# Routing of a second expert layer: four groups of one batch instead of three groups

**Profiler page.** How to read it: one execution, slowest core, us unless ns; L and a number is a source line. 1 busy time by engine, 2 the same in 40 slices (tenths; PEclk the granted TensorE clock), 3 DMA queues, 4 the chain that set the end, 5 groups by cost and what they waited for, 6 DMA issues and landing times.

```text
span 716.1 us, 13853 instructions
## 1 busy us (share of the span) xinstructions
PE 552.6 (77%) x3796; PEld 357.0 (50%) x3797; DVE 414.2 (58%) x1232; ACT 295.5 (41%) x797; POOL 361.6 (51%) x567
## 2 busy tenths in 40 slices
PE   0866628999999988998859996458788777489990
PEld 0423213555554445454549886135445555288880
DVE  5566764667768667767545553356456663345543
ACT  1577724444444333532325554125324314245550
POOL 6255656566665665764444556122214166635561
PEclk9989958999999999999989999569869695989995
DMA  8999100000000000000012221300000001122226
GB/s 290 382 378 379 68 1 1 1 1 1 1 2 1 8 12 8 13 9 16 31 44 76 80 74 54 115 0 2 1 1 1 2 31 41 49 68 80 75 63 187
DMA packets 40357, 47.42 MB, mean 66 GB/s; under 512 B 4464, under 2 KB 27632, under 8 KB 40048
## 3 DMA queue, kind: packets, MB, share of 16 engines
q1 hardware_dynamic: 35696, 37.30, 15.9%
q0 software_dynamic: 4608, 9.48, 3.9%
HBM read 16.16 MB, written 30.60 MB: 65 GB/s over the span
## 4 chain that ended last, share of the span: by engine, by line
PE 48%; DVE 12%; issue 11%; POOL 8%; POOLq 8%; ACT 6%; DMA 3%; DVEq 2%; SPq 1%; ACTq 0%
PE bank L1222 12%; PE bank L799 8%; PE bank L1230 5%; ACT probs L875 4%; PE bank L788 3%; POOL slot_rows L462 3%; PE bank L811 2%; PE bank L1584 2%; PE bank L821 2%; PE bank L1214 2%; PE bank L1568 2%; POOL probs L907 1%; POOLq L668 1%; POOLq L911 1%; PE bank L1597 1%
## 5 line engine op out<-in xcount | busy, mean ns | idle before, releaser
L875 ACT ACTIVATE probs<-bank 128x512 f32<-128x512 f32 (+1 forms) x192 | 87.1, 528 | 135.1 <-PE bank L788 133.0
L1143 POOL DMA_INDIRECT results<-big,homes x80 | 76.4, 955 | 76.3 <-ACT big L1285 75.7
L907 POOL TENSOR_SCALAR_AFFINE_SELECT probs<-probs 128x128 f32<-128x128 f32 (+1 forms) x192 | 60.7, 340 | 68.4 <-ACT probs L875 68.1
L1222 PE MATMUL bank<-big,probs 128*128 128x128 f32 x640 | 93.5, 291 | 1.4
L799 PE MATMUL bank<-probs,big 128*64 128x256 f32 (+3 forms) x512 | 86.0, 459 | 11.1 <-POOL probs L907 11.0
L1222 PEld LDWEIGHTS bank<-big,probs 128*128 128x128 f32 x640 | 80.6, 198 | 10.9 <-issue 6.7
L912 POOL TENSOR_TENSOR first_two<-probs 128x384 f32<-128x384 f32 x64 | 64.2, 1002 | 17.2 <-issue 15.3
L1277 ACT ACTIVATE big<-bank 128x256 f32<-128x256 f32 x80 | 30.7, 383 | 70.5 <-PE bank L1222 70.0
L799 PEld LDWEIGHTS bank<-probs,big 128*64 128x64 f32 x512 | 31.7, 138 | 46.0 <-issue 25.2
L1304 DVE COPY homes<-big 128x1 int32 (+1 forms) x80 | 12.3, 154 | 68.7 <-PE bank L1214 68.7
L1517 POOL TENSOR_SCALAR_AFFINE_SELECT big<-big 128x512 f32<-128x512 f32 x32 | 20.0, 650 | 61.5 <-ACT big L1695 61.4
(11 more groups left out here) (233 smaller groups left out, 1094.9 us busy)
## 6 DMA issues: line engine op xcount, KB each, us to landing
slot_rows<-blank SPq DMA_DIRECT2D x2, 9804.0 KB, 43.8
big<-slot_rows SPq DMA_DIRECT2D x80, 64.5 KB
qks<-results SPq DMA_DIRECT2D x16, 256.0 KB, 4.5
wff<-in_ffn_in SPq DMA_DIRECT2D x1, 2304.0 KB, 13.0
results<-big,homes POOLq DMA_INDIRECT x80
wfo<-in_ffn_out SPq DMA_DIRECT2D x1, 1152.0 KB, 13.3
x<-in_x_in SPq DMA_DIRECT2D x4, 256.0 KB, 3.6
out<-x SPq DMA_DIRECT2D x4, 256.0 KB, 2.7
```

The costliest lines, as they stand in the source:

```text
L875: se.activation(probs[:, g, 512 * c:512 * c + WIDTH[c]], SB[c][:, 0:WIDTH[c]], ACT.Exp).then_inc(S["expd"], 1)
L907: last = ge.affine_select(out=blk, in_=blk, compare_op=ALU.is_ge, fill=0.0, base=0, pattern=[[0, n], [1, P]] if n > 1 else [[1, P]], chann ...
L1143: nc.gpsimd.indirect_dma_start(yg[f][:, :], bass.IndirectOffsetOnAxis(homes[:, j:j + 1], 0), ys[:, j % NB, :], None).then_inc(stored_y[j % ...
L1222: last = te.matmul(MID[k][:, c * P:(c + 1) * P], wst[:, k, c * P:(c + 1) * P], xT[:, k, :], start=True, stop=True)
```

**Old kernel.**

- profiled execution, time: 717.96 us
- its span: 716.1 us
- TensorE matmul busy: 552.6 us (77%)
- TensorE weight loads busy: 357.0 us (50%)
- VectorE busy: 414.2 us (58%)
- GpSimd busy: 361.6 us (51%)
- ScalarE busy: 295.5 us (41%)
- chain that ended last: TensorE, GpSimd: 48%, 8% and 8% in its queue
- line 462, scatters of gated rows of the second layer: 32 of 964 ns

**Task.**

```python
scores_aE = x_aD @ router_DE                       # 2048 tokens, 8 experts
topv_aK, topi_aK = jax.lax.top_k(scores_aE, 2)
gates = sigmoid(scores of the two, -inf elsewhere)
routed = x_aD[None] * gates[:, :, None]
h = silu(routed @ w_in_eDF) * (routed @ w_swiglu_eDF)
out = (silu(x @ w_in_shared.T) * (x @ w_swiglu.T)) @ w_out_shared.T + sum_e(h @ w_out_eFD)
x = x + retention(layernorm(x))                    # block 3
x = x + out(layernorm(x))                          # block 4, the second expert layer
```

**Patch.** The second layer is routed in four groups, one for each batch. In the last batch of the retention the scores, counts and slots of batch 0, the normalising and transposing of batch 1 and the statistics of batch 2 stand a tile earlier. GpSimd issues the first four scatters of batch 0 right after the retention's loop and then those of each batch in turn. The shared expert's pieces and the routing of batches 1 to 3 are interleaved in another order on TensorE, ScalarE and VectorE. Ahead of the gates' first operation stands a drain. For the first expert layer the order stays what it was.

```diff
-        GROUPS = [((0,), (1,), (2,), (3,)), ((0,), (1, 2), (3,))]
+        GROUPS = [tuple((b,) for b in range(B))] * 2
...
             act.wait_ge(S["picked"], sum(len(GROUPS[e]) for e in range(f)) + q + 1)
+            se.drain()
@@ meet_pe @@
-            shared_mid_pe(pe, f, 1, 1)
-            if f == 1:
-                route_count_pe(pe, 1, 1, SMALL)
-                route_score_pe(pe, 1, 3, SMALL)
-            shared_mid_pe(pe, f, 2, 0)
-            shared_down_pe(pe, f, 1)
-            route_count_pe(pe, f, len(GROUPS[f]) - 1, SMALL)
-            shared_mid_pe(pe, f, 2, 1)
-            shared_mid_pe(pe, f, 3, 0)
-            shared_down_pe(pe, f, 2)
-            shared_mid_pe(pe, f, 3, 1)
-            shared_down_pe(pe, f, 3)
+            shared_down_pe(pe, 1, 0)
+            shared_mid_pe(pe, 1, 1, 0)
+            route_turn_pe(pe, 1, 3, TURN_B)
+            shared_mid_pe(pe, 1, 1, 1)
+            route_count_pe(pe, 1, 2, SMALL)
+            route_score_pe(pe, 1, 3, SMALL)
+            shared_down_pe(pe, 1, 1)
+            shared_mid_pe(pe, 1, 2, 0)
+            shared_mid_pe(pe, 1, 2, 1)
+            route_count_pe(pe, 1, 3, SMALL)
+            shared_down_pe(pe, 1, 2)
+            shared_mid_pe(pe, 1, 3, 0)
+            shared_mid_pe(pe, 1, 3, 1)
+            shared_down_pe(pe, 1, 3)
@@ meet_act @@
-            shared_silu_act(act, f, 1, 1)
-            if f == 1:
-                route_counted_act(act, 1, 1, SMALL)
-                route_gates_act(act, 1, 1)
-                route_rows_act(act, 1, 1, range(2 * TT))
-                route_scored_act(act, 1, 2, SMALL)
-            shared_silu_act(act, f, 2, 0)
...
+                shared_silu_act(act, 1, 1, 0)
+                route_turned_act(act, 1, 3, TURN_B)
+                shared_silu_act(act, 1, 1, 1)
+                route_counted_act(act, 1, 2, SMALL)
+                route_gates_act(act, 1, 2)
+                route_scored_act(act, 1, 3, SMALL)
+                route_rows_act(act, 1, 2, range(TT))
+                shared_silu_act(act, 1, 2, 0)
+                shared_silu_act(act, 1, 2, 1)
+            route_counted_act(act, f, 3, SMALL)
+            route_gates_act(act, f, 3)
+            route_rows_act(act, f, 3, range(TT))
@@ meet_dve @@
+                route_pick_dve(1, 2, 0)
+                route_normalise_dve(1, 3)
+                shared_hide_dve(1, 1, 0)
+                route_pick_dve(1, 2, 1)
+                shared_add_dve(1, 0)
+                shared_hide_dve(1, 1, 1)
+                route_slots_dve(1, 2)
+                route_pick_dve(1, 3)
+                shared_hide_dve(1, 2, 0)
+                shared_add_dve(1, 1)
+                shared_hide_dve(1, 2, 1)
+                route_slots_dve(1, 3)
@@ retain_dve @@
-                    if final and t == 2:
-                        route_pick_dve(1, 0)
-                    elif final and t == 3:
-                        route_slots_dve(1, 0)
...
+                    if final and t == 1:
+                        route_normalise_dve(1, 1)
                     if not first:
                         r_norm_dve(dve, b - 1, o_, t)
...
-                    if b >= 2:
-                        if t == 0:
-                            route_stats_dve(1, b - 2)
-                        elif t == 2:
-                            route_normalise_dve(1, b - 2)
+                    if b >= 2 and t == 0:
+                        route_stats_dve(1, b - 2)
+                    elif b == 2 and t == 2:
+                        route_normalise_dve(1, 0)
+                    elif final and t == 1:
+                        route_pick_dve(1, 0)
+                    elif final and t == 2:
+                        route_slots_dve(1, 0)
+                    elif final and t == 3:
+                        ve.drain()
+                        route_stats_dve(1, 2)
@@ retain_dve @@
             r_norm_dve(dve, B - 1, 1, 0)
-            route_stats_dve(1, 2)
+            route_pick_dve(1, 1, 0)
             r_norm_dve(dve, B - 1, 1, 1)
+            route_normalise_dve(1, 2)
             r_norm_dve(dve, B - 1, 1, 2)
-            route_normalise_dve(1, 2)
+            route_pick_dve(1, 1, 1)
             r_norm_dve(dve, B - 1, 1, 3)
             shared_hide_dve(1, 0, 0)
             shared_hide_dve(1, 0, 1)
+            route_slots_dve(1, 1)
             r_add_dve(dve, B - 1, 1)
             ve.drain()
             route_stats_dve(1, 3)
-            route_normalise_dve(1, 3)
-            shared_add_dve(1, 0)
-            route_pick_dve(1, 1)
@@ retain_pool @@
+            scatter_pool(pool, 1, 0, range(TT))
             route_power_pool(pool, 1, 2)
             affine(B - 1)
-            scatter_pool(pool, 1, 0, range(TT))
+            scatter_pool(pool, 1, 0, range(TT, 2 * TT))
             route_power_pool(pool, 1, 3)
-            scatter_pool(pool, 1, 0, range(TT, 2 * TT))
-            scatter_pool(pool, 1, 1, range(4 * TT))
-            scatter_pool(pool, 1, 2, range(2 * TT))
+            for q in range(1, B):
+                scatter_pool(pool, 1, q, range(2 * TT))
@@ retain_pe @@
+                    if final and t == 1:
+                        route_score_pe(pe, 1, 0, TURN_B)
+                    elif final and t == 2:
+                        pe.wait_ge(S["x_copied"], B + 2)
+                        route_count_pe(pe, 1, 0, TURN_B)
                     r_average_pe(pe, te, b, n, t)
...
                         elif t == 1:
-                            route_score_pe(pe, 1, 0, TURN_B)
+                            pe.wait_ge(S["sc_out"], len(GROUPS[0]) + 1)
+                            route_turn_pe(pe, 1, 1, TURN_B)
                         elif t == 2:
-                            route_count_pe(pe, 1, 0, TURN_B)
-                        else:
-                            pe.wait_ge(S["cnt_out"], len(GROUPS[0]) + 1)
-                            route_turn_pe(pe, 1, 1, TURN_B)
+                            route_score_pe(pe, 1, 1, TURN_B)
@@ retain_pe @@
-            route_score_pe(pe, 1, 1, SMALL)
+            pe.wait_ge(S["sc_out"], len(GROUPS[0]) + 2)
             route_turn_pe(pe, 1, 2, TURN_B)
             r_out_pe(pe, te, B - 1, 1)
+            route_count_pe(pe, 1, 1, SMALL)
             route_score_pe(pe, 1, 2, SMALL)
             pe.wait_ge(S["r_added"], B)
-            shared_down_pe(pe, 1, 0)
-            shared_mid_pe(pe, 1, 1, 0)
-            route_turn_pe(pe, 1, 3, TURN_B)
@@ retain_act @@
                     elif t == 1:
                         route_scored_act(act, 1, 0, TURN_B)
+                        route_turned_act(act, 1, 1, TURN_B)
                     elif t == 2:
+                        route_counted_act(act, 1, 0, TURN_B)
                         route_gates_act(act, 1, 0)
-                        route_rows_act(act, 1, 0, range(TT))
+                        route_scored_act(act, 1, 1, TURN_B)
+                        route_rows_act(act, 1, 0, range(2))
                     else:
-                        route_counted_act(act, 1, 0, TURN_B)
-                        route_turned_act(act, 1, 1, TURN_B)
+                        route_rows_act(act, 1, 0, range(2, TT))
@@ retain_act @@
             route_turned_act(act, 1, 2, TURN_B)
-            route_scored_act(act, 1, 1, SMALL)
-            shared_silu_act(act, 1, 1, 0)
-            route_turned_act(act, 1, 3, TURN_B)
+            route_counted_act(act, 1, 1, SMALL)
+            route_gates_act(act, 1, 1)
+            route_scored_act(act, 1, 2, SMALL)
+            route_rows_act(act, 1, 1, range(TT))
```

More of the change, by code:

```diff
@@ L1076, in meet_pe @@
                 shared_down_pe(pe, 0, 0)
-            shared_mid_pe(pe, f, 1, 1)
-            if f == 1:
-                route_count_pe(pe, 1, 1, SMALL)
-                route_score_pe(pe, 1, 3, SMALL)
-            shared_mid_pe(pe, f, 2, 0)
-            shared_down_pe(pe, f, 1)
-            route_count_pe(pe, f, len(GROUPS[f]) - 1, SMALL)
-            shared_mid_pe(pe, f, 2, 1)
-            shared_mid_pe(pe, f, 3, 0)
-            shared_down_pe(pe, f, 2)
-            shared_mid_pe(pe, f, 3, 1)
-            shared_down_pe(pe, f, 3)
+                shared_mid_pe(pe, 0, 1, 1)
+                shared_mid_pe(pe, 0, 2, 0)
+                shared_down_pe(pe, 0, 1)
+                route_count_pe(pe, 0, 3, SMALL)
+                shared_mid_pe(pe, 0, 2, 1)
+                shared_mid_pe(pe, 0, 3, 0)
+                shared_down_pe(pe, 0, 2)
+                shared_mid_pe(pe, 0, 3, 1)
+                shared_down_pe(pe, 0, 3)
+                return
+            shared_down_pe(pe, 1, 0)
[12 more added lines that the diff above has]
+            shared_down_pe(pe, 1, 3)
         def meet_act(act, f):
-            final = len(GROUPS[f]) - 1
             if f == 0:
@@ L1099, in meet_act @@
                 route_scored_act(act, 0, 3, SMALL)
-            shared_silu_act(act, f, 1, 1)
-            if f == 1:
-                route_counted_act(act, 1, 1, SMALL)
-                route_gates_act(act, 1, 1)
```

(25 more changed lines are left out.)

**Forecast.** GpSimd's 32 scatters were taken to set the second expert layer's start; 5 to 6 us gained from the removed pause, less about 1 us for the last count, gave about -4.5 us: 713.9 us, range 708.5 to 720.

**After the run.** New time over old: 0.9899, so faster.

The kernel after took 710.96 us, the median of four runs (707.41 to 713.59), against 719.03 us before (the three runs named above and a fourth): a ratio of 0.9899 with a 95% interval of 0.9861 to 0.9937. Its profiled execution took 713.17 us, with a span of 711.3 us against 716.1.

What follows compares the result with a forecast made beforehand.

Steps and rivals of the forecast that it cites:

- The bound: At the second expert layer's start: GpSimd's 32 scatters, 1.26 us apart, about 40 us, set the end; only pauses can be won.
- The transpose at 629.22 us: On TensorE after the last scatter, which starts at 623.29 and lands 2.27 us later: taken as the first unit transpose.
- The start of batch 1: GpSimd's scatters of batch 1, after the last batch's layernorm power: estimated to start near 588.5 us instead of 594.26.
- the split: Second layer's routing: batch 1 gets its slots alone, without the joint count with batch 2, which removes GpSimd's pause.
- the early scatters: On GpSimd: four scatters of batch 0 run before the last group norm; no separate size was given.
- the split's pause: GpSimd's idle of 6.37 us after batch 0's eight scatters, waiting for the joint count of batches 1 and 2; removed.
- The cost of the late add: On VectorE: pick (4.3 us) and count and slots (about 3) delay the last residual add and statistics some 7 us.
- A pause of about 1 us for the last count: On TensorE: the last batch's count stands behind one shared down projection and two shared input blocks; can cost about 1 us.
- slow case: TensorE stays slow, last count near 611, batch 3's scatters start after 614: about 721 us; slower by over 1% 0.11.
- The forecast sum of 4.5 us: Whole kernel: 5 to 6 us gained at the scatters, less a pause of about 1 us; about -4.5 us.
- Within 1%: Whole kernel's time: a change of at most 1%, chance 0.62; faster by over 1% had 0.27.

**Why the prediction was right, and where it was not.**

**The main cause.** The second layer's units start when the last of 32 scatters has landed, and GpSimd issues them one by one, 1.26 us apart. The gain is that GpSimd is done with batch 0's eight before the last batch's layernorm power comes, and that the rest no longer wait for a joint count of two batches; each pays only with the other. Counted from one mark, GpSimd's power for batch 1's statistics in the retention's last batch, the last scatter starts 73.38 us after it in the kernel before and 67.80 in the kernel after, 5.58 us less. With GpSimd's new order alone (four scatters of batch 0 right after the retention's loop, the other four ahead of the last power) it is 73.68 (time ratio 1.0, interval 0.9973 to 1.0027), with the batches routed one by one but GpSimd's order of before 72.84 (ratio 0.9971, interval 0.9943 to 0.9999). The change as a whole has a ratio of 0.9899, interval 0.9861 to 0.9937. That is about 7.3 us, with an interval from 4.5 to 10.0 that holds what the trace shows.

**The bound was right.** The forecast said that GpSimd's scatters set the end and that only pauses could be won. After the change the first unit transpose on TensorE starts 72.61 us after the mark instead of 78.24, and from there to the end of the span it is 88.4 us against 88.0: the units kept their work, and nothing was given back behind them. The transpose at 629.22 us that the forecast called the first is the second; the first starts at 628.15, which changes nothing in its sum.

**The start of batch 1 was right.** It was forecast near 588.5 us and came at 588.92. The idle of 6.37 us ahead of batches 1 and 2 did vanish. The last residual add was forecast 7 us later and came 6.35 us later from the mark (34.58 against 28.23). That sum was partly luck. The forecast took 4.3 us for the pick and about 3 for count and slots. In the trace the shared products ahead of the add end 30.38 us after the mark instead of 28.17, so what stands ahead of them, the pick above all, cost 2.2 us; the add follows them 4.2 us later instead of 0.1, so count and slots cost 4.1. The two misses nearly cancel. The forecast named both the split and the early scatters, but it credited the gain to the split's pause; that was too simple. With the split and GpSimd's order of before, batch 1 starts only 0.64 us earlier than before, because GpSimd, which waited 3.48 us for the last batch's power halfway through batch 0, is still scattering batch 0.

**The cost of the late add was read wrongly.** The forecast treated the delayed add as what sets batch 1's start and so as a price on the path. With the add and the last batch's statistics put ahead of batch 1's slots, the last batch's power moved 3.0 us earlier, but the last scatter only 0.26 (some 0.9 without a slower TensorE clock in that one execution, an estimate), and the time was 712.7 us, no gain over 710.96. Batch 1's gated rows and, for batch 2, TensorE's shared pieces end almost together with that power. So the add was one of two nearly equal paths, and taking its delay away pays next to nothing by itself.

**A pause of about 1 us for the last count did not come.** TensorE's last count began at 605.08 us, well before the 611 that the forecast named for its slow case, and batch 3's first scatter started at 609.20, one regular step behind batch 2's last. It was close: batch 3's gating began at 607.35, and where a scatter had to wait for gated rows (with the add put first) it started about 1.5 us after their gating began, so by this estimate batch 3 was ready only some 0.35 us before its turn. The forecast sum of 4.5 us was short by this pause. The same 16 matmuls of a shared down projection did take 3.73 and 3.76 us in two places and 2.05 in two others, but of the two shared input blocks ahead of the last count, only the first ran slow (1.92 and 1.40 us against 1.02 and 1.02). The granted clock was 0.50 from 585.6 to 589.2 us, where the first of them ran, and 1.00 from 606.6 to 608.7, where the third did: 1.2 and 2.4 GHz. The Trainium skill, in "TensorE: Matmul & The Clock Gate", part 1 (the HAM clock gate), names these two rates; the trace agrees, with 3.73 us at one and 2.05 at the other for the same work.

**The size and the chances.** Forecast was 713.9 us, measured 710.96, inside the range of 708.5 to 720. "Within 1%" was called the likeliest, at 0.62, and the ratio of 0.9899 fell just beyond it. The term that was too small is the gain at the last scatter: 4.5 us forecast, 5.58 in the trace. The slow case was also priced too high: 721 us for a last batch that starts after 614, while before the change, in an execution of 717.96 us, its eight scatters already start at 614.46.

**What stays open.** GpSimd's new order holds two moves that no run takes apart: the first four scatters right after the retention's loop, and the second four ahead of the last batch's power. With the batches routed one by one and GpSimd's order of before, the fourth scatter starts at 579.50 us, then GpSimd idles 3.48 us for that power, and batch 1 starts at 590.30. Had the second four filled that wait, 1.26 us apart, and the power of 1.04 us followed them, batch 1 would have started near 586.8, an estimate. So about 3.5 of the 5.1 us by which batch 1 starts earlier in the whole change than in that run (38.61 us after the mark against 43.71) may come from the place of the power, and only the rest from the early start.

That routing pieces stand a tile earlier inside the retention was not tried alone. Batch 0's slots came 12.74 us after the mark (563.05 less 550.31) instead of 15.64, yet with the tile order of before and GpSimd's new order the first scatter started 15.96 us after it, and 17.24 in the change: there the slots were in time and the gated rows held it. So this move is not what brought the early start; whether it helps batch 1 is not shown.

**What to carry to other kernels.**

When one engine issues a fixed row of equal pieces, count its first start and its pauses, not its busy time; an earlier start is worth nothing while a later piece waits for something else, and an earlier piece is worth nothing while the queue is still full. Look for the pair of moves, and test each alone. Before pricing a delay, see what ends next behind it: here the next path stood less than 1 us away.

**What the hardware showed beside this.**

Five single executions reached the same mark, in code that these kernels share but for a few drains, between 546.59 and 552.00 us. This spread of 5.4 us is as large as the effect. Differences of span between two traces mislead here: the run with the batches routed one by one and GpSimd's order of before has a span of 711.4 us, that of the full change 711.3. Counted from the mark, their last scatters stand 5.04 us apart (72.84 and 67.80), and the timed ratios 0.9971 and 0.9899 agree with that.

A scatter of 128 rows held GpSimd for 0.96 us and the next followed 1.26 us after its start, also where it followed without any wait. The Trainium skill, in "GPSIMD Engine Reference", section 8 (key points), names GpSimd as the only engine for indirect DMAs, and all scatters here stand in its timeline; no run here tried another engine.
